# One step of a fused transformer kernel in another order: both attentions' first scores in front of the loop, the turn of y ahead of the router's logits, projections among the queries

## The edit

- The first scores of both attentions (`scores1(s, 0)`, `scores2(s, 0)`) stand in front of the loop, after all projections of the queries. Attention 2 thus runs one tile earlier in the loop: in iteration p its tile p is turned and multiplied with the values, where the kernel before did that for tile p - 1.
- `Y`, the turn of attention 1's result, stands at the head of the step, ahead of `K` and of the router's logits (`choices`), which were the last work of the step before.
- `H` stands behind the query projection 4, `k2` and `q2` behind 5; the ranks stand in front of query projection 3 instead of 5. The biased copies of `q2` move from ScalarE to VectorE.
- The first two chunks of the gated FF's output stand within the last iteration; `X` and `C` of the next group stand among the chunks of attention 1's output. The value projections of both attentions stand in iteration 0.
- The order of the shared banks (`psum_uses`, not shown) follows.

```diff
@@ -47,7 +47,9 @@
 EW1, EW2, EB1, EB2, EN = 0, FF, FF + FC * P, FF + FC * P + FC, FF + FC * P + FC + P
 
 RN, RT, RI, ROW = 0, P, 2 * P, 2 * P + 1
-RANKS_AT = 5
+RANKS_AT = 3
+H_AT = 5
+K2_AT = 6
 SLOTS = 6
 BANKS = 4
 
...
@@ -586,15 +588,20 @@
                     pool.wait_ge(attn2_consts, 2)
                     wait_read(pool, s, "k2")
                     spread(s, 0)
+                    if s.attn1:
+                        spread(s, 1)
                 if s.attn1 and not s.attn2:
                     pool.wait_ge(next_rows, 2)
                     inverse_root("next", 2 * TILES, next_var_ready, 2, next_rstd_ready)
-                if s.attn1:
-                    normalise(s, 0)
                 for p in range(TILES):
                     if s.attn1:
+                        if p == 0:
+                            normalise(s, 0)
                         gated(s, p)
-                    if s.attn2 and p + 1 < TILES:
+                    if s.attn1 and s.attn2 and p + 2 < TILES:
+                        pool.wait_ge(score2_full, s.item2(p) + 1)
+                        spread(s, p + 2)
+                    if s.attn2 and not s.attn1 and p + 1 < TILES:
                         if p:
                             pool.wait_ge(score2_full, s.item2(p - 1) + 1)
                         spread(s, p + 1)
...
@@ -746,56 +750,56 @@
                     if not s.attn2:
                         free(s, "X0", affine(xnT, take(s, "X0"), LN_G, LN_B))
                     keys1_in(s, "K", k1T)
-                if s.route and not s.attn1:
+                    queries1_in(s, range(0, H_AT))
+                else:
                     route_in(s)
-                if s.attn1:
-                    for h in range(HP):
-                        if s.route and h == RANKS_AT:
-                            route_in(s)
-                        free(s, f"Q{h}", nc.scalar.copy(qT[:, h, :], take(s, f"Q{h}")[:]))
                 if s.attn2:
                     free(s, "H", affine(hnT, take(s, "H"), LN1_G, LN1_B))
+                if s.attn1:
+                    queries1_in(s, range(H_AT, K2_AT))
+                if s.attn2:
                     act.wait_ge(attn2_consts, 2)
                     keys2_in(s)
                 if s.attn1:
+                    queries1_in(s, range(K2_AT, HP))
                     exp1(s, 0)
-                if s.attn2:
-                    queries2_in(s)
-                if not s.attn1:
+                else:
                     values2_in(s)
                 for p in range(TILES):
                     if s.attn1:
-                        if p == 1:
+                        tanh(s, p)
+                        if p == 0:
+                            if s.attn2:
+                                exp2(s, 0)
+                                values2_in(s)
                             keys1_in(s, "V", v1)
-                        tanh(s, p)
+                        if s.attn2:
+                            copy_out("2", pT2, s, p)
                         if p + 1 < TILES:
                             exp1(s, p + 1)
-                    if s.attn1 and s.attn2 and p == 0:
-                        values2_in(s)
-                    if s.attn1 and s.attn2 and p:
-                        copy_out("2", turned2(s, p - 1), s, p - 1)
-                    if s.attn1 and p:
-                        out1(s, p - 1)
-                    if s.attn2:
+                        if p:
+                            out1(s, p - 1)
+                        copy_out("1", pT1, s, p)
+                        if s.attn2 and p + 1 < TILES:
+                            exp2(s, p + 1)
+                    else:
                         exp2(s, p)
-                    if s.attn2 and not s.attn1 and p:
-                        copy_out("2", turned2(s, p - 1), s, p - 1)
-                    if s.attn1:
-                        copy_out("1", pT1, s, p)
-                if s.attn2:
+                        if p:
+                            copy_out("2", turned2(s, p - 1), s, p - 1)
+                if not s.attn1:
                     copy_out("2", turned2(s, TILES - 1), s, TILES - 1)
+                if s.prepare:
+                    next_context(s.g + 1)
                 if s.attn1:
                     out1(s, TILES - 1)
                 if s.prepare:
-                    next_context(s.g + 1)
                     next_x(s.g + 1)
+                    free(s, "X", affine(xnT, take(s, "X"), LN_G, LN_B))
+                    free(s, "C", affine(cnT, take(s, "C"), CLN_G, CLN_B))
                 if s.attn1:
                     act.wait_ge(y1_full, s.g + 1)
                     nc.scalar.copy(yT[:].rearrange("p (t b i) -> p b t i", t=TILES, b=PER_TILE),
                                    side_y.rearrange("p b (t i) -> p b t i", t=TILES)).then_inc(y1_read, 1)
-                if s.prepare:
-                    free(s, "X", affine(xnT, take(s, "X"), LN_G, LN_B))
-                    free(s, "C", affine(cnT, take(s, "C"), CLN_G, CLN_B))
                 if s.attn2:
                     free(s, "G", affine(h2T, take(s, "G"), LN2_G, LN2_B))
 
...
@@ -962,6 +966,17 @@
                 step(nc.vector.reduce_sum(position[:], spots[:], AX_X))
                 nc.vector.tensor_copy(position_i[:], position[:]).then_inc(positions_ready, 1)
                 step(nc.vector.tensor_copy(next_at[:, 0], next_at[:, TILES]))
+
+            def queries2_in(s):
+                dve.wait_ge(attn2_consts, 2)
+                dve.wait_ge(bank_full[s.bank("q2")], s.full("q2"))
+                bank = shared[s.bank("q2")][:].rearrange("p (s t j) -> p s t j", s=2, t=TILES)
+                for half in range(2):
+                    for b in range(PER_TILE):
+                        last = nc.vector.tensor_scalar(q2X[:, half, :, b * SEQ:(b + 1) * SEQ], bank[:, half],
+                                                       own_half[:, b:b + 1], bias_q[:, half, b:b + 1], ALU.mult,
+                                                       ALU.add)
+                last.then_inc(bank_free[s.bank("q2")], 1)
 
             def scores1_in(s, p):
                 dve.wait_ge(score1_full, s.item1(p) + 1)
@@ -1007,22 +1022,32 @@
                     split_x(s, "X0")
                     dve.wait_ge(rows1_in, 32)
                     next_moments(1)
+                if s.attn2:
+                    queries2_in(s)
                 if s.attn1:
                     scores1_in(s, 0)
+                    if s.attn2:
+                        scores2_in(s, 0)
                     sums1(s, 0)
+                    gate_times(s, 0)
                 for p in range(TILES):
                     if s.attn1:
                         if p + 1 < TILES:
                             scores1_in(s, p + 1)
-                        gate_times(s, p)
-                    if s.attn2:
+                        if p:
+                            gate_times(s, p)
+                        elif s.attn2:
+                            out2(s, 0)
+                        if s.attn2 and p + 1 < TILES:
+                            scores2_in(s, p + 1)
+                        if s.attn2 and p:
+                            out2(s, p)
+                        if p + 1 < TILES:
+                            sums1(s, p + 1)
+                    else:
                         scores2_in(s, p)
-                    if s.attn1 and p + 1 < TILES:
-                        sums1(s, p + 1)
-                    if s.attn1 and s.attn2 and p:
-                        out2(s, p - 1)
-                    if s.attn2 and not s.attn1 and p > 1:
-                        out2(s, p - 2)
+                        if p > 1:
+                            out2(s, p - 2)
                     if s.attn1 and not s.attn2 and p == 1:
                         next_shift(1)
                 if s.attn1 and not s.attn2:
@@ -1041,8 +1066,8 @@
                     next_moments(s.g + 2)
                 if s.attn2 and not s.attn1:
                     out2(s, TILES - 2)
+                    out2(s, TILES - 1)
                 if s.attn2:
-                    out2(s, TILES - 1)
...
@@ -1051,6 +1076,8 @@
                     wait(dve, scattered, 16 * TILES * (s.g - 1))
                     moments("rows", tiles_in(z))
                     once("rows", 0, 0).then_inc(var_ready, 1)
+                    if s.prepare:
+                        split_x(s, "X")
                     dve.wait_ge(rstd_ready, 2 * s.g)
                     normed(z, rows_out[:, :, RN:RN + P], 0).then_inc(h2_ready, 1)
                     step(nc.vector.tensor_scalar(rows_out[:, :, RI], rows_out[:, :, RI], float(GT), None, ALU.add))
@@ -1249,6 +1275,21 @@
                 mm(side_router[:, 0:WIDE], below[:], chosen_wide[:])
                 mm(side_router[:, WIDE:2 * WIDE], ones[:, 0:P], chosen_wide[:]).then_inc(ranks_full, 1)
 
+            def choices(s):
+
...
@@ -1274,112 +1316,114 @@
                     pe.wait_ge(next_rows, 2)
                     done(s, "X0", turn(claim(s, "X0"), xh))
```

(169 more changed lines are left out.)

## The program it belongs to

```
x = x + xattn(layernorm(x), ctx)     # attention 1: 16 heads of 64, one shared k and v, plus a gated FF of 512
x = x + ffn(layernorm(x))            # attention 2: 16 heads of 8, then a mixture of 8 experts
# xattn: xn = ln(x); q = xn @ Wq; k, v = cn @ Wkv
#        out = softmax(q k^T / 8) v @ Wo + (silu(gate) * h) @ Wff2,   h, gate = xn @ Wff1
# ffn:   hn = ln(x); softmax attention with biases; x = x + o @ wo + bo
#        hn2 = ln(x); idx = argmax(hn2 @ gate_w + gate_b); out = x + expert[idx](hn2)
```

## Baseline

| | before |
|---|---|
| time of the runs, median of 3 | 655.22 us |
| the profiled execution: its own time | 653.62 us |
| the profiled execution: span of the trace | 651.7 us |
| mean granted TensorE clock | 0.959 |
| busy, share of the span: TensorE / its weight load | 86% / 66% |
| busy: VectorE / ScalarE / GpSimd | 66% / 60% / 48% |
| one full step (copy of y to copy of y) | 62.5 us |

### Profiler output for the unedited kernel

How to read it: one execution, slowest core, us unless ns; L and a number is a source line. 1 busy time by engine, 2 the same in 40 slices (tenths; PEclk the granted TensorE clock), 3 DMA queues, 4 the chain that set the end, 5 groups by cost and what they waited for, 6 DMA issues and landing times. The chain is left out here.

```text
span 651.7 us, 18570 instructions
## 1 busy us (share of the span) xinstructions
PE 557.5 (86%) x7401; PEld 432.8 (66%) x7401; DVE 431.2 (66%) x1104; ACT 391.4 (60%) x656; POOL 312.0 (48%) x312
## 2 busy tenths in 40 slices
PE   2788999999999999999898989998998574299994
PEld 1666666776676677667666766676666353299994
DVE  5572696479558955885687558836973554477873
ACT  3574786468647755775586458746771250378881
POOL 6261652266246615661566147514741711267774
PEclk9899999999999999999999999999999677599998
DMA  9660000000000000000000000030000590223330
GB/s 221 156 210 1 3 2 2 2 2 25 12 1 11 18 10 1 12 18 9 2 10 19 10 1 12 26 143 5 18 19 1 119 232 9 81 83 96 98 102 20
DMA packets 25546, 29.64 MB, mean 45 GB/s; under 512 B 5743, under 2 KB 21108, under 8 KB 25472
## 3 DMA queue, kind: packets, MB, share of 16 engines
q1 hardware_dynamic: 22688, 22.26, 13.0%
q0 software_dynamic: 2784, 6.32, 2.9%
HBM read 16.86 MB, written 12.16 MB: 45 GB/s over the span
## 5 line engine op out<-in xcount | busy, mean ns | idle before, releaser
L500 POOL TENSOR_TENSOR rstd_rows<-var_rows,minus_half 128x8 f32<-128x8 f32 (+1 forms) x16 | 21.5, 1343 | 175.8 <-DVE var_rows L855 117.7
L664 ACT COPY pT<-shared 128x512 f32<-128x512 f32 x128 | 68.2, 584 | 6.0 <-PE shared L1180 5.8
L1130 PE MATMUL score<-oT,wo_s 64*128 64x256 f32 x512 | 59.3, 382 | 3.0 <-ACT oT L670 3.0
L555 POOL TENSOR_TENSOR ffT<-ffT,tanh_g 128x512 f32<-128x512 f32 x32 | 40.9, 1278 | 41.6 <-DVE tanh_g L937 35.1
L887 DVE TENSOR_REDUCE max<-score 128x16 f32<-128x1024 f32 x32 | 39.1, 1223 | 28.2 <-PE score L1130 27.5
L1130 PEld LDWEIGHTS score<-oT,wo_s 64*128 64x128 f32 x512 | 50.1, 187 | 9.8 <-issue 3.4
L929 DVE RECIPROCAL stage<-shared 128x128 f32<-128x128 f32 x32 | 29.7, 928 | 33.6 <-PE shared L1130 33.6
L670 ACT COPY oT<-shared 128x512 f32<-128x512 f32 x64 | 34.4, 589 | 29.0 <-PE shared L1130 28.9
L755 ACT COPY qT<-shared 128x512 f32<-128x512 f32 x64 | 37.6, 587 | 13.2 <-PE shared L1130 7.5
L892 DVE TENSOR_REDUCE max<-score 128x16 f32<-128x1024 f32 x32 | 38.2, 1193 | 10.4 <-PE score L1130 10.3
L637 POOL DMA_INDIRECT out_x<-qT,token_i x39 | 38.9, 997 | 11.3 <-issue 11.3
(11 more groups left out here) (190 smaller groups left out, 1465.8 us busy)
## 6 DMA issues: line engine op xcount, KB each, us to landing
sorted_in<-filling SPq DMA_DIRECT2D x8, 642.5 KB, 11.5
qT<-sorted_in SPq DMA_DIRECT2D x39, 128.5 KB
expert_all<-in_experts SPq DMA_DIRECT2D x2, 2312.0 KB, 9.4
wo_s<-in_wo SPq DMA_DIRECT2D x2, 512.0 KB, 9.2
out_x<-qT,token_i POOLq DMA_INDIRECT x39, 2.4
x_s<-in_x SPq DMA_DIRECT2D x2, 256.0 KB, 4.0
expert_all<-in_ctx SPq DMA_DIRECT2D x2, 256.0 KB, 4.5
stage<-in_wq SPq DMA_DIRECT2D x1, 512.0 KB, 3.7
```

The source lines that it names most:

```text
L555: nc.gpsimd.tensor_tensor(ffT[:, p, :], ffT[:, p, :], tanh_g[:], ALU.mult).then_inc(gated_ready, 1)
L664: free(s, name, nc.scalar.copy(to[:, half * HP // 2:(half + 1) * HP // 2, :], take(s, name)[:].rearrange("p (h t) -> p h t", h=HP // 2)))
L1130: return nc.tensor.matmul(to, lhsT, rhs, start=start, stop=stop)
```

## Expected

TensorE was taken to bound full steps (busy 57.77 of 62.50 us). Per step -1.6 + 2 + 1, partly absorbed, gives +0.5; seven steps +3.5, drain -2: 1.5 to 2 us more, 657.0 us, range 649 to 663.

## On the chip

The kernel needs nearly the same time, 0.47% more.

The changed kernel takes 657.48 us (median of 20 runs, 654.22 to 659.65), the kernel before 654.58 us (median of 20, 652.16 to 656.23). The ratio is 1.0047, with a 95% interval of 1.0032 to 1.0061: slower by 0.5%, or 2.9 us. The profiled execution has a span of 655.6 us (before 651.7) at the same mean clock, 0.959.

What follows compares the result with a forecast made beforehand.

Steps and rivals of the forecast that it cites:

- The head of the step: Start of each full step: about 1.8 of 2.2 us of TensorE's waits go, less some 0.2 for y's copy.
- the drain step: Step with attention 2 alone: Y preceded the logits there, so about 2 us go once.
- The loop: Loop over tiles: TensorE waits 1.6 us before the first turn, about 1.3 twice next iteration; some 2 us more.
- The step that failed: In the loop: the gate's product waits behind both score pairs and the sums, 2.4 + 2.4 + 1.4 + 0.7 us.
- The end of the step: Before the output projection: o2 no longer covers o1's copies, so the 0.25 us wait becomes about 1.3.
- The sum: Whole kernel: +0.5 us per step, +3.5 for seven steps, drain -2; about 1.5 to 2 us more.
- partly absorbed: Within one full step: the terms -1.6 + 2 + 1 us are taken to give only +0.5 us.

## Looking back

### Why the prediction was right, and where its reasons were not

**Outcome.** The prediction forecast a small loss of 1.5 to 2 us: 657.0 us in a range of 649 to 663. Measured were 657.48 us against 654.58, 2.9 us more, ratio 1.0047 (1.0032 to 1.0061).

**The main cause.** In one step the new order takes 1.98 us of TensorE's waits away at the head and adds 1.94 us in the loop over the tiles and 1.02 us at the end; a regular step, from one copy of y to the next, grew from 63.08 to 63.57 us. Two losses are shown, each of about 1 us per step and each enough to turn the sign when it is taken away; the two were not taken away together. First, VectorE's chain of softmax work, from the first scores to the division that frees the bank for the last tile's second gate projection, now holds 29.0 us of work where it held 26.7, and still idles 0.97 us for TensorE's first values. With one swap that takes this idle time out (the first division behind the second tile's scores) the kernel took 648.39 us, 0.9925 of the kernel before, and the middle steps 62.54 us instead of 63.57. Second, attention 2's last values no longer cover ScalarE's copies of attention 1's last output, and TensorE waits 1.27 us there instead of 0.25. With those values put back behind attention 1's the kernel took 648.66 us, 0.9938 of the kernel before, and the middle steps 62.56 us.

**The head of the step: right.** It said that some 1.8 us of the 2.2 us of waits for the router's and attention 2's inputs would go. They went from 2.20 to 0.22 us. With the router's logits alone put back to the end of the step the kernel took 670.3 us, 1.72 us more per middle step, so the gain is on the path. For the drain step, which has attention 2 alone, it said 2 us once: the first positions from the router come 1.96 us earlier there (8.15 us after the last copy of y, before 10.11).

**The loop: right in size and place, wrong in its cause.** It set VectorE's 6.9 us up to the first gate's product against 5.5 us of TensorE's work (6.8 and 5.8 in the trace) and expected some 2 us more of waits, before the first turn of attention 2 and twice in the next iteration; measured were 4.06 us against 2.12, at those places (1.29, 1.17 and 1.30 us, and 0.30 later). The step that failed is the reason, that the gate's product (ScalarE's tanh times the gate, which frees a shared bank) "now stands behind both score pairs and the sums". With the product moved ahead of them, none of its three waits was left, yet the middle steps took the same: 63.58 us as the mean of five (63.57 without it). TensorE's waits then stood in front of other turns, and 0.56 us in front of the projection for the bank that the division frees. What costs is the length of VectorE's chain up to that division, which this edit left at 30.0 us, wherever TensorE happens to stand when it catches up. That kernel's 662.16 us come from the first step, where the same edit made the first copy of y 6.3 us late.

**The end of the step: right.** It expected 1.3 us in place of 0.25; the trace has 1.27, and putting the values back gave all of it.

**The sum: right, partly by luck.** Its terms for one step, -1.6, +2 and +1 us, add up to +1.4, and it took 0.9 off as "partly absorbed" without saying where; the +0.5 that was left met a regular step's +0.49. The waits as measured, -1.98, +1.94 and +1.02, add up to +0.98 us (4.57 to 5.55). The other 0.49 us went because the rest of TensorE's step, counted from start to start without these waits, became shorter by as much, spread over many groups of matmuls with at most 0.3 us in each; what did that is open. TensorE's idle time is counted from modelled ends, so waits are not time one for one.

The total was met by differences that don't follow the sum, either. The seven full steps cost 3.6 us between the marks as forecast (3.5), but +2.39 us of it is the first. That step has no logits, so its head gained nothing (1.97 us of waits before, 1.86 after; with the logits put back it kept its length, 63.35 us against 63.34) and the losses in the loop and at the end stand alone. The five middle steps cost only 1.60 us together, since one of them was 0.88 us longer in the kernel before than the other four; the last cost 0.63 us with the same work ahead of its end (-0.39 as it stands). The step with attention 1 alone, which the sum left out, became some 0.5 us longer besides 1.02 us of work that moved into it. The stretch behind the last full step was 1.19 us shorter where 2 was forecast, but the same program took 147.00 to 149.98 us there in four runs, at granted clocks from 0.90 to 0.77, so that this difference shows little.

**A rival that the trace rules out.** The biased copies of q2 on VectorE take 1.90 us per step, and in the loop the engine hardly rests. But they end at 265.27 us, and VectorE then idles 0.69 us for TensorE's first scores; they are ahead of the chain, not in it. What the other moves are worth one by one (the ranks, H and k2 among the queries, the early chunks, the value projections) was not measured.

The Trainium skill (Perfetto Trace Analysis, Optimization Strategies) advises to optimize the engines that block the critical path when the matmul engine is idle. The runs agree with an addition: of several waits for one busy engine, taking one away gains what shortens that engine's chain (0.97 us of idle time gave 1.03 us per step), and an order that left the chain as long as it was gained nothing.

### What to carry to other kernels

When an engine waits at several places for another that works nearly without a pause, don't add the waits up: find the last place at which the busy engine's chain is awaited, and ask what shortens the chain up to there. Here a chain of 29 us of work had 0.97 us of idle time, and swapping two of its parts gave all of it back. And when work is moved forward, ask what it used to cover where it stood; the last values of one attention had been hiding the copies of the other.

### What the runs showed of the hardware that was not expected

A small operation of VectorE, an addition of a constant to 128x4 numbers, took 0.17 us in the kernel before and takes 1.25 us after the change. In the kernel before it ran ahead of GpSimd's sum:

```profile
246.98 0.17 DVE L1056 TENSOR_SCALAR rows_out<-rows_out 128x4 f32<-128x4 f32 x1
```

```profile
247.50 1.28 POOL L619 TENSOR_TENSOR rows_out<-x,z 128x512 f32<-128x512 f32 x1
```

After the change, with the split of x in front of it, it starts 0.21 us after GpSimd's sum and ends 0.03 us after it (316.49 against 316.46 us):

```profile
315.24 1.25 DVE L1083 TENSOR_SCALAR rows_out<-rows_out 128x4 f32<-128x4 f32 x1
```

```profile
315.03 1.43 POOL L626 TENSOR_TENSOR rows_out<-x,z 128x512 f32<-128x512 f32 x1
```

With attention 2's last values put back, it started behind the end of that sum (312.76 against 312.50 us) and took 0.16 us again. The same holds at all 48 places in the six traces: at the 20 where it starts 0.2 us behind GpSimd's sum it takes 1.24 to 1.26 us, and at the 28 where the two don't overlap 0.15 to 0.17. The Trainium skill (SBUF — State Buffer, Who interferes with whom) says that VectorE and GpSimd share a pair of ports which one of them holds for a whole instruction while the other is blocked, and that a VectorE operation with a constant can need that pair. The traces fit that; none isolates it. It did not show in the time here: TensorE's turn of those rows needs only the operation ahead of it, and started without an idle time in front of it (316.31 us).
